# First maxima before the last rotary groups, query/key groups and output projection begun in odd slots, transposes ahead of the values

### Which function is being tuned?

```python
x = L0_attn_x
x = _layernorm(x + _L0_attn_ref(x, wq, wk, wv, wo))   # rope, causal softmax, 32 heads
x = _layernorm(x + _L0_ffn_ref(x, w1, mean_w1, w2, mean_w2, w3, mean_w3))
#   W = mean + mean(|w - mean|) * sign(w - mean);  silu(x W1.T) * (x W3.T) W2.T, width 1792
x = _layernorm(x + _L1_attn_ref(x, wq, wk, wv, wo))   # the same attention, other rotary tables
x = _layernorm(x + _L1_ffn_ref(x, w_idx, absmax, bias))  # 4-bit code book weights, 512 x 512
return x
```

### Which lines change?

It moves the rotary work of groups 6 and 7 and the low planes 4 to 7 on DVE into slots 0 to 3. In layer 1 it gives groups 5 to 7 of the prologue other banks, so that the first scores wait for four rotary groups only. Query/key groups and the output projection each begin one slot earlier, in odd slots; the layernorm transposes of batches 0 and 1 begin two slots earlier and each stands ahead of a values projection. ScalarE sends the maxima ahead of the swap. In layer 0 the query and key weights are loaded and split by tiles of 128 output channels, in place of tiles of 128 input channels. In layer 1 each load of x (two halves of 1 MB in slot 13) becomes four in slots 14, 15, 18 and 19.

```diff
--- before.py
+++ after.py
@@ -188,7 +188,7 @@
-    c, r = divmod(s + 10, 32)
+    c, r = divmod(s + 11, 32)
@@ -202,14 +202,14 @@
-    c, r = divmod(s - 46, 32)
+    c, r = divmod(s - 45, 32)
...
     for b in range(B - 1):
-        r = s - (32 * b + 71 if b < B - 2 else 121)
+        r = s - (32 * b + 69 if b < B - 2 else 121)
@@ -337,16 +337,16 @@
         def qk_bank(n):
-            first = (0, 1, 2) if following else (3, 4, 5)
+            first = (0, 1, 2) if following and n < 4 else (3, 4, 5)
...
-        wq_in = [sem(f"wq_in{k}") for k in range(KT)]
+        tile_in = [[sem(f"w{n}_tile_in{c}") for c in range(KT)] for n in "qk"]
...
         trig_in, const_in, consts, ones_set = sem("trig_in"), sem("const_in"), sem("consts"), sem("ones_set")
-        raw_in, x_hi_done, x_split, x_loaded = [sem(f"raw_in{k}") for k in range(KT)], sem("x_hi_done"), sem("x_split"), sem("x_loaded")
+        raw_in, x_hi_done, x_split, x_loaded = [sem(f"raw_in{k}") for k in range(KT)], sem("x_hi_done"), sem("x_split"), [sem("x_loaded0"), sem("x_loaded1")]
@@ -389,6 +389,9 @@
+        def w_tile(w, c):
+            return w[:, :, c * P:(c + 1) * P]
@@ -479,9 +482,12 @@
                     sp.dma_start(xraw[:, k, :], xt_in[0][0][:, k, :]).then_inc(raw_in[k], 16)
-                load_weight(1)
...
             sp.dma_start(sinr[:, :], sin_in).then_inc(trig_in, 16)
+            if split_x:
+                for c in range(1, KT):
+                    for n in range(2):
+                        sp.dma_start(w_tile(wraw[n], c), w_tile(wts[n], c)).then_inc(tile_in[n][c], 16)
@@ -598,14 +604,14 @@
-            def load(b):
+            def load(b, pair, half):
...
                         pool.wait_ge(prev_lo_stored[t], 16)
-                for half, dst in zip(xt_in, (x_hi, x_lo)):
-                    pool.dma_start(dst[:, :, :], half[b]).then_inc(x_loaded, 16)
+                ks_ = slice(2 * pair, 2 * pair + 2)
+                pool.dma_start((x_hi, x_lo)[half][:, ks_, :], xt_in[half][b][:, ks_, :]).then_inc(x_loaded[pair], 16)
@@ -728,8 +734,8 @@
                     pool.tensor_tensor(split(i, 1), m.made[:, p % 2, :], split(i, 0).bitcast(F32), ALU.subtract).then_inc(lo_made, 1)
-                if not split_x and s % 32 == 13 and s // 32 + 1 < B:
-                    load(s // 32 + 1)
+                if not split_x and s % 32 in (14, 15, 18, 19) and s // 32 + 1 < B:
+                    load(s // 32 + 1, s % 32 // 18, s % 2)
@@ -764,8 +770,12 @@
         def _(act):
+            def tile_high(n, c):
+                act.wait_ge(tile_in[n][c], 16)
+                act.activation(w_tile(w_hi[n], c), w_tile(wraw[n], c), ACT.Copy).then_inc(w_hi_done[n], 1)
             def weight_hi(n, k):
-                act.wait_ge(wq_in[k] if n == 0 else w_in[n], 16)
+                act.wait_ge(w_in[n], 16)
@@ -834,17 +844,21 @@
             if split_x:
-                for k in range(KT):
-                    act.dma_start(wraw[0][:, k, :], wts[0][:, k, :]).then_inc(wq_in[k], 16)
+                for n in range(2):
+                    act.dma_start(w_tile(wraw[n], 0), w_tile(wts[n], 0)).then_inc(tile_in[n][0], 16)
...
                     act.activation(x_hi[:, k, :], xraw[:, k, :], ACT.Copy).then_inc(x_hi_done, 1)
-                    weight_hi(0, k)
-                for k in range(KT):
-                    weight_hi(1, k)
+                    if k < 2:
+                        tile_high(k, 0)
+                for c in (1, 2):
+                    tile_high(0, c)
+                    tile_high(1, c)
...
                     plane_high(n)
+                if split_x and n < 2:
+                    tile_high(n, 3)
@@ -870,11 +884,11 @@
                     act.activation(tile_hi(t).bitcast(F32R), pj[:, :], ACT.Copy).then_inc(prev_hi, 1)
+                if s % 4 == 1 and 5 <= s <= NH + 1:
+                    send_max((s - 5) // 4)
...
                     swap(n)
-                if s % 4 == 1 and 5 <= s <= NH + 1:
-                    send_max((s - 5) // 4)
@@ -922,13 +936,19 @@
+            def tile_low(n, c):
+                dve.wait_ge(w_hi_done[n], c + 1)
+                dve.tensor_tensor(w_tile(w_lo[n], c), w_tile(wraw[n], c), w_tile(w_hi[n], c).bitcast(F32),
+                                  ALU.subtract).then_inc(w_done[n], 1)
...
                     dve.tensor_tensor(x_lo[:, k, :], xraw[:, k, :], x_hi[:, k, :].bitcast(F32), ALU.subtract).then_inc(x_split, 1)
-                    weight_lo(0, k)
-                for k in range(KT):
-                    weight_lo(1, k)
+                    if k < 2:
+                        tile_low(k, 0)
+                tile_low(0, 1)
+                tile_low(1, 1)
@@ -948,14 +968,18 @@
             rope(1)
+            if split_x:
+                tile_low(0, 2)
+                tile_low(1, 2)
...
             plane_low(1)
-            for n in range(2, GROUPS_QK):
+            if split_x:
+                tile_low(0, 3)
+                tile_low(1, 3)
+            for n in range(2, 6):
...
                     plane_low(n - 2)
-            plane_low(6)
-            plane_low(7)
@@ -1089,6 +1113,10 @@
+                if s < 2:
+                    rope(6 + s)
+                if s < 4:
+                    plane_low(4 + s)
@@ -1126,7 +1154,8 @@
                 if not split_x:
-                    pe.wait_ge(x_loaded, 32 * b)
+                    pe.wait_ge(x_loaded[0], 32 * b)
+                    pe.wait_ge(x_loaded[1], 32 * b)
@@ -1163,7 +1192,7 @@
             def first_half(s):
-                n, v, o = qk_at(s), v_at(s), o_at(s)
+                n, o = qk_at(s), o_at(s)
@@ -1177,20 +1206,6 @@
                     queries_keys(n, (0, 1))
-                if v is not None:
-                    b, t = divmod(v, TT)
-                    if t == 0:
-                        if b == 0:
-                            if split_x:
-                                pe.wait_ge(w_done[2], KT)
-                            pe.wait_ge(rope_read, 3 * GROUPS_QK)
-                        else:
-                            pe.wait_ge(swapped, 2 * GROUPS_QK * b)
-                    else:
-                        pe.wait_ge(v_copied, v)
-                        if b >= 2:
-                            pe.wait_ge(tile_done, TT * (b - 2) + t)
-                    project_values(v, range(KT))
@@ -1202,6 +1217,23 @@
+            def values_in(s):
+                v = v_at(s)
+                if v is not None:
+                    b, t = divmod(v, TT)
+                    if t == 0:
+                        if b == 0:
+                            if split_x:
+                                pe.wait_ge(w_done[2], KT)
+                            pe.wait_ge(rope_read, 3 * 5)
+                        else:
+                            pe.wait_ge(swapped, 2 * GROUPS_QK * b)
+                    else:
+                        pe.wait_ge(v_copied, v)
+                    if b >= 2:
+                        pe.wait_ge(tile_done, TT * (b - 2) + t + 1)
+                    project_values(v, range(KT))
@@ -1234,7 +1266,7 @@
                 elif part == 0 and following:
-                    pe.wait_ge(rope_read, 3 * GROUPS_QK)
+                    pe.wait_ge(rope_read, 3 * 4)
@@ -1310,13 +1342,15 @@
             for n in range(GROUPS_QK):
-                if n >= 4:
+                if following and n == 5:
+                    pe.wait_ge(prev_read, TT)
+                elif n == 4 or n > 4 and not following:
                     pe.wait_ge(rope_read, 3 * (n - 4) + 3)
+                if split_x:
+                    pe.wait_ge(w_done[n % 2], n // 2 + 1)
...
                         pe.wait_ge(x_split, k + 1)
-                    if split_x and n < 2:
-                        pe.wait_ge(w_done[n], k + 1)
@@ -1334,9 +1368,10 @@
                 if s % 2:
+                    first_half(s)
+                else:
                     second_half(s - 1)
-                else:
-                    first_half(s)
+                    values_in(s)
@@ -1350,8 +1385,10 @@
                     b, t = divmod(i, TT)
-                    if b < B - 2:
-                        pe.wait_ge(v_copied, TT * (b + 2) + t + 1)
+                    if b < B - 2 and t == 0:
+                        pe.wait_ge(swapped, 2 * GROUPS_QK * (b + 2))
+                    elif b < B - 2:
+                        pe.wait_ge(v_copied, TT * (b + 2) + t)
```

### What does the profiler show before the change?

How to read it: one execution, slowest core, us unless ns; L and a number is a source line. 1 busy time by engine, 2 the same in 40 slices (tenths; PEclk the granted TensorE clock), 3 DMA queues, 4 the chain that set the end, 5 groups by cost and what they waited for, 6 DMA issues and landing times. The chain is left out here.

```text
span 1664.0 us, 25521 instructions
## 1 busy us (share of the span) xinstructions
PE 1462.9 (88%) x8482; PEld 966.6 (58%) x8482; DVE 1015.7 (61%) x2904; ACT 723.9 (44%) x1300; POOL 956.0 (57%) x1454
## 2 busy tenths in 40 slices
PE   6679998998886789999999999866998899898686
PEld 4335555555553578788888888633554455454265
DVE  6677777677676478521421423477767767767547
ACT  3367756656654534221211222135663664654410
POOL 5337547547552768785384582434873864864543
PEclk9799999999998899999999999979999999999798
DMA  6554565665786372330230330445344345357432
GB/s 190 155 140 141 156 153 157 176 179 162 225 232 190 114 230 89 112 91 7 83 89 7 119 128 7 128 129 178 97 110 117 107 129 149 112 171 213 128 127 76
DMA packets 160691, 220.57 MB, mean 133 GB/s; under 512 B 16688, under 2 KB 122672, under 8 KB 156592
## 3 DMA queue, kind: packets, MB, share of 16 engines
q1 hardware_dynamic: 151600, 187.74, 38.7%
q0 software_dynamic: 5120, 29.36, 5.3%
q10 hardware_dynamic: 3840, 1.84, 0.4%
HBM read 152.04 MB, written 66.06 MB: 131 GB/s over the span
## 5 line engine op out<-in xcount | busy, mean ns | idle before, releaser
L964 DVE CUSTOM_DVE_ANT_0 banks<-banks,m_a_later 128x512 f32<-128x512 f32 (+3 forms) x1024 | 478.4, 516 | 195.4 <-PE banks L1229 193.8
L1229 PE MATMUL banks<-m_a_ks,m_a_qs 96*128 96x512 bf16 (+3 forms) x1024 | 231.2, 312 | 54.2 <-DVE m_a_fm L964 39.2
L1267 PE MATMUL banks<-m_a_qs,m_a_ks 99*128 99x512 bf16 (+3 forms) x1024 | 214.5, 308 | 36.3 <-DMA m_a_qs<-m_a_mneg 30.2
L820 ACT ACTIVATE m_a_pt<-banks 128x512 f32<-128x512 f32 x256 | 152.4, 595 | 196.3 <-PE banks L1267 111.2
L822 ACT ACTIVATE m_a_pt<-banks 128x768 f32<-128x768 f32 x256 | 207.3, 810 | 3.2 <-PE banks L1273 2.2
L1267 PEld LDWEIGHTS banks<-m_a_qs,m_a_ks 99*128 99x128 bf16 x1024 | 82.1, 99 | 199.6 <-issue 95.1
L1307 PE MATMUL banks<-m_a_pt,m_a_vaug 128*17 128x512 f32 (+3 forms) x2048 | 180.2, 447 | 4.6 <-ACT m_a_vaug L801 2.3
L124 PE MATMUL banks<-m_x_hi,m_part 128*128 128x512 f32 x448 | 176.2, 393 | 7.5 <-DVE m_pl L1715 4.2
L1229 PEld LDWEIGHTS banks<-m_a_ks,m_a_qs 96*128 96x128 bf16 x1024 | 94.9, 100 | 148.7 <-DVE m_a_fm L964 79.6
L126 PE MATMUL banks<-m_x_hi,m_part 128*128 128x512 f32 x448 | 175.2, 391 | 0.0
L125 PE MATMUL banks<-m_x_lo,m_part 128*128 128x512 f32 x448 | 175.1, 391 | 0.0
(11 more groups left out here) (245 smaller groups left out, 3184.8 us busy)
## 6 DMA issues: line engine op xcount, KB each, us to landing
m_a_qs<-q_planes SPq DMA_DIRECT2D x64, 192.0 KB
m_a_ks<-k_planes SPq DMA_DIRECT2D x64, 192.0 KB
x<-m_y SPq DMA_DIRECT2D x44, 256.0 KB, 2.8
m_a_wpiece<-in_w SPq DMA_DIRECT2D x84, 128.0 KB, 5.8
m_a_meanpiece<-in_mean_w SPq DMA_DIRECT2D x84, 128.0 KB, 5.6
m_raw<-in_w SPq DMA_DIRECT2D x21, 512.0 KB, 7.0
m_raw<-in_mean_w SPq DMA_DIRECT2D x21, 512.0 KB, 8.7
q_planes<-m_pl SPq DMA_DIRECT2D x24, 384.0 KB, 2.5
```

Source lines behind the costliest of these rows:

```text
L820: act.activation(pt[:, G % PTR, 0:T], ps[1][:, 0:T], ACT.Exp, scale=float(D) ** -0.5).then_inc(exp_done, 1)
L964: ins = dve.tensor_tensor_reduce(region, region, later[:, T - c:T], 1.0, LOWEST, ALU.add, ALU.max, fm[:, G // QUAD % 2, G % QUAD, i:i + 1])
L1229: return pe.matmul(ps[0][:, S_AT[i]:S_AT[i] + P * (i + 1)], qs[0:ROWS, q % RING, c0 + i * P:c0 + (i + 1) * P], ks[0:ROWS, q % RING, c0:c0 ...
L1267: return pe.matmul(ps[1][:, ST_AT[j]:ST_AT[j] + T - P * j], ks[0:rows, q % RING, c0 + j * P:c0 + (j + 1) * P], qs[0:rows, q % RING, c0 + P ...
```

### How fast was the old version?

| | |
|---|---|
| time, median of 3 runs | 1671.57 us (1665.95 to 1675.0) |
| profiled execution, its own time | 1665.74 us |
| its span | 1664.0 us |
| busy share: PE, PEld, DVE, ACT, POOL | 88%, 58%, 61%, 44%, 57% |
| 0 to 50 us (ahead of the heads, layer 0) | PE busy 26.98 us, DVE 30.68 us |
| 50 to 540 us (slots of layer 0) | PE 431.70, DVE 353.37, ACT 294.41, POOL 252.58 |
| 1055 to 1093 us (ahead of the heads, layer 1) | PE 25.90, DVE 25.87 |
| 1093 to 1580 us (slots of layer 1) | PE 419.22, DVE 348.98, ACT 253.75, POOL 287.33 |

### What was expected?

It took DVE's work before the first scores and TensorE's waits for negated maxima as the cost: 13 + 2 + 3 - 1.5 = 16.5 us, 1671.6 - 16.5 = 1655 us, range 1643 to 1667.

### Did it help?

The edit hardly moved the run time (+0.42%).

The changed kernel is slower: 1675.91 us against 1666.85 us, medians of 20 runs each, ratio 1.0042 with a 95% interval of 1.0025 to 1.0059. By the ratio that is some 7 us; the medians alone differ by 9.1. The profiled executions lie further apart, with spans of 1678.7 and 1664.0 us; 3 of those 14.7 us arise in the gated FFN between the attentions, which the change doesn't touch. TensorE's busy time is 6.5 us of the 14.7 (1469.4 and 1462.9 us), its idle time 8.3.

A forecast was written before the change was run, and what follows sets the result against it.

The forecast's parts named there:

- The first maxima come early in both layers: Before the first head of both attention layers: DVE starts row maxima after six rotary groups, saving 6.5 us a layer, 13 together.
- the moved work costs little where it lands: Slots 0 to 3: moved rotary work (4.1 us) and low planes (2.8 us) cost little, since DVE waits there for value projections.
- The one wait that the prediction named as room: First slots: DVE's wait of 3.41 us for the value projections before one L964 row, taken as room for moved work.
- 2 us for the weight tiles in layer 0: Ahead of layer 0's first rotary: first query and key tiles need 0.5 MB of weights instead of 2 MB, saving 2 us.
- 3 us for the split x loads: Steady part: splitting layer 1's x loads into four spares one wait for negated maxima per batch, 3 us in all.
- Minus 1.5 us for the swap behind the sending of maxima: ScalarE, some slots: the swap behind the sending of maxima delays the next query/key group, a loss of 1.5 us.
- The strongest way to the other side: Slots carrying maxima: 24 groups a layer each wait 0.5 us longer, 24 us lost, 1679 us; slower had chance 0.05.

### Why was the prediction wrong?

The prediction was 1655 us, 16.5 us faster, in a range of 1643 to 1667, with a chance of 0.80 for faster. The kernel took 1675.91 us and became 0.42% slower, some 7 us. (A change within 0.5% either way had been given 0.15, a greater loss 0.05.)

The main cause is the order of the slots. With query/key groups, output projection, transposes and swap put back as before and all the rest of the change kept, the kernel took 1649.31 us, ratio 0.9900 to the kernel before, where the whole change has 1.0042. The order costs 1.42%, some 24 us (19 to 29 by the 95% intervals), and hides a gain of 1.0%, some 17 us. Two hand-overs between engines account for it within the intervals:

- The transposes begin two slots earlier, the query/key groups only one. The low half of the first two transposed tiles goes into the buffers from which the last two groups' planes are being stored, and the values projection stands behind it. In layer 0 TensorE stood 5.29 and 4.58 us at two of these. With buffers of their own for these tiles the kernel took 1661.03 us, ratio 0.9982: 0.6%, 10 us (4 to 16).
- The query/key chain moved into odd slots, where the maxima of a quad are sent, and ScalarE swaps the halves of a group behind that sending. At 21 groups the swap stood behind it, 17.9 us in all. With the swap put ahead of it again, and nothing else changed besides the buffers, the kernel took 1651.22 us, ratio 0.9889: 0.9%, 15 us (7 to 24), as fast as with the whole order put back. That the place of this call costs the time is shown; the way from it to TensorE is not. TensorE's wait for the swap fell from 27.4 to 5.0 us, but its idle time didn't fall, since the scores then waited for the maxima, and with the whole order put back that wait for the swap is 31.3 us in a kernel just as fast. In the profiled pair TensorE's busy time fell instead, from 1463.2 to 1453.0 us for the same 8482 matmuls, at a mean granted clock of 0.962 in place of 0.955; but at equal mean clocks (0.957 or 0.958) the repeated executions of the two kernels still lie apart, 1658.4 to 1662.9 us against 1650.6 to 1652.5.

Point by point:

- **The first maxima come early in both layers.** Right in the start, wrong in what is left of it. DVE read the first scores 13.1 us earlier in layer 0 and 9.1 us in layer 1, but the first exponential came only 2.0 and 0.8 us earlier. The step that failed is "the moved work costs little where it lands". The first four slots of layer 0 took 24.3 us where they had taken 13.0, those of layer 1 16.5 where they had taken 11.8. In layer 0, two rotary groups, low planes and the low halves of the value weights now stand between two heads' maxima in DVE's one queue, and TensorE stood 6.85 us for those weights. With their high halves made earlier on ScalarE the projection moved by 1.3 us only, and DVE then worked without a gap until the low halves were done, so it was DVE's queue. The one wait that the prediction named as room, 3.41 us, is half of the 6.9 us of work that it moved. In the first four slots of layer 1 too TensorE waited for DVE's maxima, 2.94 and 2.38 us at its two longest stops. The term was 13 us, 15 with the weight tiles. With only these two parts of the change in place the kernel measured 6 us of gain (ratio 0.9964), and with the rest of the change kept, putting the rotary work back ahead of the first slot cost 0.2%, within the intervals.
- **2 us for the weight tiles in layer 0.** Not separated. The first scores came 13.1 us earlier where 11.4 were counted, and that bears it out for the start; like the rest it was gone by the first exponential.
- **3 us for the split x loads.** The mechanism was right and the size was off. With the order put back in both, the new loads brought 0.64%, 10.7 us (5 to 17), ratio 0.9900 with them and 0.9964 without: TensorE's wait for the negated maxima in layer 1 fell from 17.4 to 5.2 us. The prediction took the mean of all such waits, 3 us, for each batch. The ones behind the loads are 6.47, 4.89 and 2.03 us, the first of them for a transfer issued at 1130.28 us, with the pair of loads issued at 1129.63 and 1130.28. A mean over waits of different causes was the wrong row to price by. Nor were there 23 of them: the 40.1 us are waits of TensorE's weight loads and the 30.2 us of its matmuls, largely the same stops seen twice (eight of the ten end at the same moment as one of the 13, at 1142.70 us for instance a wait of 6.47 us and one of 7.39), so TensorE stood some 30 us, not 70. The Trainium skill, in "DMA: Bandwidth & Descriptors", section "Issuing engines are not separate DMA queues", states that transfers started by ScalarE, SyncE or GpSimd end up on the same 16 DMA engines and interleave. By that rule the trace agrees: the loads were issued by GpSimd, and ScalarE's small transfer held up the scores until 12.4 us after its issue. Whether the smaller pieces or their other slots brought the gain wasn't tried.
- **Minus 1.5 us for the swap behind the sending of maxima.** The step was named and under-sized: 15 us by the ratios, ten times as much, and some five times even at the low end of the interval (7 us). No row stood behind its price, and each of the 21 swaps stood 0.85 us behind the sending. The swap begins a chain: swap, two rotary operations of GpSimd, the high plane, behind it on ScalarE the exponential, its mask on GpSimd, the values. With GpSimd's masks left out in both, the changed order with its buffers was as fast as the old one (0.9842 and 0.9854), so, to the 0.6% that these two leave open, the delay costs only together with GpSimd's masks. How it travels along the chain is argued from the code, not shown.
- **The wait for the stores of planes.** Not in the prediction at all, and so put at nothing; it cost 10 us. The diff shows it: two slots less for the transposes, one for the groups, one buffer for both.
- **The strongest way to the other side** came near the number, 24 us lost and 1679 us, in part by luck. It was right that work in the slots that carry the maxima waits. But it priced 0.5 us at each of 48 groups, and 10 of the 24 us measured are waits for stores at a few places.

The terms as measured, -6.0 for the front with the weight tiles, -10.7 for the loads, +10 for the stores and +15 for the swap, give +8 us beside 7 measured. The sum closes because the kernel with both hand-overs mended and the kernel with the old order measured alike (0.9889 and 0.9900); each term by itself is known to 4 to 9 us only.

### What carries over to other kernels?

When work moves by different numbers of slots, list for each shared buffer who still reads it, and count the slots left between: one slot, or 4 us, is too little for a store that lands after 8. On an engine's in-order queue, put the operation that begins a chain over several engines ahead of the one that has a slot to spare, and try such a place by itself, since one call's place was worth 0.9% here. A wait that goes when a kernel gets faster need not be what made it slow: look for a fast kernel that still has it. A wait removed at the front of a phase is only worth what the first thing behind it that waits for something else lets through.

### What was not expected of the hardware?

Two loads of 1 MB each, begun on GpSimd's queue, held up a small transfer of ScalarE (48 x 128 in bf16, 12 KB) so long that TensorE stood up to 6.47 us for it; in four pieces, put in other slots than the transfer, they left waits of at most 1.9 us in layer 1. A store of 384 KB issued at 300.87 us landed only some 8 us later, while the median of such stores is 3.7 us after and 2.5 us before. Two executions with nearly the same idle time of TensorE (193.9 and 195.2 us) and the same matmuls had busy times 10.2 us apart, at mean granted clocks of 0.955 and 0.962; a single pair of profiles can so show a gain as clock that, over the repeated executions, is there at equal mean clock too. And with a head's exponential and mask put ahead of a group's planes, on ScalarE and GpSimd, the kernel with the own buffers took 2.2% longer, 37 us.
